# Unrolled loops, row maxima 20 steps ahead of the scores, twelve weight buffers and a shared last stage in an attention and expert layer

**Profile.** How to read it: one execution, slowest core, us unless ns; L and a number is a source line. 1 busy time by engine, 2 the same in 40 slices (tenths; PEclk the granted TensorE clock), 3 DMA queues, 4 the chain that set the end, 5 groups by cost and what they waited for, 6 DMA issues and landing times.

```text
span 1703.1 us, 36927 instructions
## 1 busy us (share of the span) xinstructions
PE 1431.1 (84%) x12032; PEld 672.1 (39%) x12032; DVE 1096.2 (64%) x3118; ACT 742.0 (44%) x1186; POOL 241.1 (14%) x381
## 2 busy tenths in 40 slices
PE   6888999999999899999899999897900099998980
PEld 4451133333333233333333333223700098888870
DVE  5559978778788688778678778201789822222226
ACT  2440045555556455555456556574400044444430
POOL 3332000000000000000000000001300134444440
PEclk9995589999999999999999999998955599999995
DMA  6999500311312212303203200002630069899966
GB/s 211 338 350 280 190 6 5 117 54 46 91 43 73 66 39 74 95 9 91 78 9 91 80 5 5 8 8 72 216 111 0 7 197 255 253 260 255 258 162 203
DMA packets 199015, 200.55 MB, mean 118 GB/s; under 512 B 30320, under 2 KB 188016, under 8 KB 197776
## 3 DMA queue, kind: packets, MB, share of 16 engines
q1 hardware_dynamic: 189648, 186.01, 35.5%
q0 software_dynamic: 9216, 12.59, 4.0%
HBM read 145.56 MB, written 57.14 MB: 119 GB/s over the span
## 4 chain that ended last, share of the span: by engine, by line
PE 52%; DMA 14%; DVE 14%; issue 10%; ACT 6%; POOL 2%; POOLq 0%; SPq 0%; DVEq 0%; ACTq 0%
PE banks L1188 14%; PE banks L1227 14%; PE banks L1238 13%; DMA summed<-y_sb,idx_s 13%; ACT probs L690 5%; PE banks L1202 5%; DVE dump L860 4%; DVE top_i L985 2%; DVE top_v L982 2%; DVE logits L989 2%; POOL parts L569 2%; PE banks L1322 2%; PE banks L1388 2%; DVE mpart L864 1%; PE banks L1250 1%
## 5 line engine op out<-in xcount | busy, mean ns | idle before, releaser
L690 ACT ACTIVATE probs<-banks 128x1024 f32<-128x1024 f32 (+3 forms) x640 | 538.6, 893 | 501.9 <-PE banks L1202 408.7
L860 DVE CUSTOM_DVE_ANT_0 dump<-banks,bq_sb 128x512 f32<-128x512 f32 (+3 forms) x896 | 519.5, 630 | 114.7 <-PE banks L1227 113.4
L1227 PE MATMUL banks<-K,Q 96*128 96x512 bf16 (+3 forms) x1280 | 473.1, 378 | 16.5 <-issue 9.8
L1188 PE MATMUL banks<-Q,K 99*128 99x512 bf16 (+3 forms) x1280 | 402.9, 352 | 19.4 <-ACT probs L690 15.3
L1238 PE MATMUL banks<-probs,Vs 128*32 128x512 f32 (+3 forms) x2560 | 300.3, 541 | 0.2 <-ACT probs L690 0.2
L1227 PEld LDWEIGHTS banks<-K,Q 96*128 96x128 bf16 x1280 | 125.0, 98 | 361.0 <-DVE mpart L860 199.9
L864 DVE TENSOR_REDUCE mpart<-banks 128x1 f32<-128x512 f32 (+3 forms) x384 | 190.1, 551 | 68.0 <-PE banks L1227 67.0
L1388 PE MATMUL banks<-xgT,w_sb 128*128 128x128 f32 x1536 | 198.1, 289 | 1.2 <-DVE xgT L1041 1.2
L1388 PEld LDWEIGHTS banks<-xgT,w_sb 128*128 128x128 f32 x1536 | 189.0, 200 | 10.3 <-issue 10.3
L1188 PEld LDWEIGHTS banks<-Q,K 99*128 99x128 bf16 x1280 | 119.5, 98 | 183.4 <-ACT probs L690 122.5
L749 ACT ACTIVATE hid<-banks,b_c 128x128 f32<-128x128 f32 x384 | 108.4, 372 | 129.6 <-PE banks L1388 129.4
(11 more groups left out here) (131 smaller groups left out, 1043.4 us busy)
## 6 DMA issues: line engine op xcount, KB each, us to landing
w_sb<-L_ffn_W SPq DMA_DIRECT2D x240, 256.0 KB
bq_sb<-bias_wide SPq DMA_DIRECT2D x8, 2048.0 KB, 8.8
Q<-q_split SPq DMA_DIRECT2D x32, 384.0 KB, 3.7
K<-k_split SPq DMA_DIRECT2D x32, 384.0 KB, 4.6
v_groups<-v_st SPq DMA_DIRECT2D x8, 1024.0 KB, 5.9
Vs<-v_groups SPq DMA_DIRECT2D x8, 1024.0 KB, 5.3
q_split<-parts SPq DMA_DIRECT2D x16, 384.0 KB, 4.3
k_split<-parts SPq DMA_DIRECT2D x16, 384.0 KB, 3.5
```

What stands on the lines that cost most here:

```text
L690: nc.scalar.activation(probs[:, kt % 2, half, :, q0:QB], ps[:, 2 * half:2 * half + 2, q0:QB], ACT.Exp).then_inc(s["exp_done"], 1)
L860: V.tensor_tensor_reduce(out=dump[:, place, 0:width], in0=bank[:, 0:width], in1=bq_sb[:, p, h, col:col + width][:, ::-1], scale=1.0, scala ...
L1188: last = mm(ps[:, h, q0:QB], lhsT=Ks[p][0:ROWS + MROWS, h, kt * P:(kt + 1) * P], rhs=Qs[p][0:ROWS + MROWS, h, qb * QB + q0:(qb + 1) * QB], ...
L1227: mm(ring_bank(g - 1, (qb, kt, h))[:, 0:(hi - lo) * P], lhsT=Qs[p][0:ROWS, h, i * P:(i + 1) * P], rhs=Ks[p][0:ROWS, h, lo * P:hi * P], sta ...
```

**Old kernel.**

| quantity | value |
|---|---|
| median of three runs | 1703.63 us |
| profiled execution, its own time | 1704.93 us |
| its span in the trace | 1703.1 us |
| busy: TensorE, VectorE, ScalarE, GpSimd | 84%, 64%, 44%, 14% |
| granted TensorE clock over the span, mean | 0.908 |
| chain that ended last: TensorE, DMA, VectorE, issue | 52%, 14%, 14%, 10% |
| last stage alone, 1668.50 to 1703.10 us: VectorE busy, DMA share | 26.43 us, 0.75 |

**Reference program.**

```python
q = (x @ WQ.T + bQ)...; k = ...; v = ...
scores = jnp.einsum('bhqd,bhkd->bhqk', q, k) / sqrt(16) + rel_bias
attn = softmax(where(causal, scores, -inf)); out = attn @ v
x = layernorm(x + out @ WO.T + bO)
logits = xf @ Wr.T                                  # 4096 x 48
vals, idx = jax.lax.top_k(logits.T, 128)
w = jax.nn.softmax(vals, axis=-1)
xg = xf[idx]
h = gelu(einsum('ecd,esdm->ecsm', xg, W1) + b1)     # S=4, M=256
y = einsum('ecsm,esmk->ecsk', h, W2) + b2
x = layernorm(x + zeros.at[idx].add(y * w))
```

**Modification.** Every loop of the engines is written out. The maxima run 20 steps ahead of the scores instead of 40, and those of a group's fourth unit come in another order. The rows of maxima of the third and fourth unit are turned in the same group, at steps 5 and 21. The expert weights get twelve buffers, nine of them loaded after the first norm, W1 in one DMA per expert with two rows of it per partition; outputs of experts get four buffers instead of two, the gathers run six ahead instead of four, and their index copies go from GpSimd to VectorE. The last stage loads all eight chunks at once, four rows per partition, and most of its normalising goes to ScalarE.

```diff
+WBUF, LOW = 12, 3
+LATER = 8
+GAHEAD = 6
...
+AHEAD = 20
+ROWS_AT = {5: (0, 2), 21: (0, 3), 25: (1, 0), 33: (1, 1)}
+OUT_AT = {1: (-1, 3), 5: (0, 0), 13: (0, 1), 25: (0, 2)}
...
@@ def max_chunk(qb, kt):
-    return (kt % 4, kt // 4) if kt < 4 * qb else (4 * qb + 3 - kt, qb)
+    order = [(j % 4, j // 4) for j in range(4 * qb)] + [(3 - j, qb) for j in range(4)]
+    if qb == NQB - 1:
+        order = order[0:5] + order[13:16] + order[8:12] + order[5:8] + order[12:13]
+    return order[kt]
...
+def max_step(t):
+
+    return ((t + AHEAD) // GROUP_STEPS,) + unit_of_step((t + AHEAD) % GROUP_STEPS)
...
+def has_max(g, t):
+    return not isinstance(g, int) or 0 <= g + max_step(t)[0] < GROUPS
...
+def body_steps(g):
+    return range(GROUP_STEPS - AHEAD if isinstance(g, int) and g < 0 else 0, GROUP_STEPS)
...
@@ def expert_load(sp, e, n):
-            for sl in range(S):
-                sp.dma_start(w1_sb[:, n, sl, :, :],
-                             W1[bass.ds(e, 1), sl].rearrange("e (t p) m -> p (e t) m", p=P)).then_inc(w_loaded[n], 16)
...
+            sp.dma_start(w1_of[n][:, :, :, :], W1[e:e + 1].rearrange("e s (p t) m -> p (e s) t m", p=P)
+                         ).then_inc(w_loaded[n], 16)
...
@@ def phase(g, hg, p):
-                for qb in range(NQB):
-                    if qb == 0:
-                        max_rows(g, p, NQB - 1)
-                        if has_before:
...
-                    else:
-                        if has_next:
-                            max_rows(g + 1, 1 - p, qb - 1)
-                        store_att(g, hg, p, qb - 1)
+                if has_before:
+                    store_att(g - 1, hg - 1 + p, 1 - p, NQB - 1)
...
+                max_rows(g, p, 2)
+                store_att(g, hg, p, 0)
+                store_att(g, hg, p, 1)
                 if has_two_on:
 
                     sp.wait_ge(s["negmax_done"], NQB * g + NQB)
                     load_bias_q(hg + 1, p)
-                    for c in range(4):
+                max_rows(g, p, 3)
+                if has_next:
+                    max_rows(g + 1, 1 - p, 0)
+                store_att(g, hg, p, 2)
+                for c in range(4):
+                    if c == 2 and has_next:
+                        max_rows(g + 1, 1 - p, 1)
+                    if has_two_on:
 
                         sp.wait_ge(s["s_ready"], 2 * (GROUP_STEPS * g + SCORE_STEPS[3] + 4 * c + 4))
                         load_chunk(hg + 1, p, c)
...
-            for n in range(NBUF // 2):
-                expert_load(sp, n, n)
-            max_rows(0, 0, 2)
-            for n in range(NBUF // 2, NBUF):
+            for n in range(LOW):
                 expert_load(sp, n, n)
...
             sp.dma_start(acc_dram[:, :], x1_dram[:, :]).then_inc(s["acc_copied"], 16)
+            for e in range(LOW, WBUF):
+                expert_load(sp, e, e)
...
-            with sp.Fori(0, E // NBUF - 1) as i:
-                for n in range(NBUF):
-                    sp.wait_ge(s["yT_ready"], NBUF * i + n + 1)
-                    expert_load(sp, NBUF * i + NBUF + n, n)
+            for k in range(E - WBUF):
+                sp.wait_ge(s["yT_ready"], k + 1 + LATER * k // (E - WBUF - 1))
+                expert_load(sp, WBUF + k, k % WBUF)
...
+            for c in range(CHUNKS):
+                sp.dma_start(fin[:, c], sum_rows(acc_dram, c)).then_inc(acc_loaded[c], 16)
...
@@ gpsimd
-            def gather(e, n):
-                nc.gpsimd.tensor_copy(idx_c[:, n, :], idx[:, bass.ds(e, 1)]).then_inc(s["idx_copied"], 1)
+            def gather(e, j):
                 hold(pool, s["idx_copied"], e + 1, s["pool_passed"])
...
-            def scatter(e, n, more):
-
-
-                nc.gpsimd.tensor_copy(idx_s[:, n, :], idx[:, bass.ds(e, 1)]).then_inc(s["idx_kept"], 1)
+            def scatter(e, w, more):
+
                 if more:
-                    hold(pool, s["xg_turned"], e + 1, s["pool_passed"])
-                    gather(e + NBUF, n)
-                hold(pool, s["idx_kept"], e + 1, s["pool_passed"])
+                    hold(pool, s["xg_turned"], e + GAHEAD - NBUF + 1, s["pool_passed"])
+                    gather(e + GAHEAD, w + GAHEAD)
                 hold(pool, s["y2_scaled"], e + 1, s["pool_passed"])
                 hold(pool, s["scattered"], 16 * e, s["pool_passed"])
...
@@ scalar
+            def fin_norm(c, pieces):
+                act.wait_ge(s["fin_shift"], c + 1)
+                for v in pieces:
+                    last = nc.scalar.activation(fin[:, c, v], fin[:, c, v], ACT.Identity, bias=fshift[:, c, v:v + 1],
+                                                scale=frstd[:, c, v:v + 1])
+                last.then_inc(s["fin_done"], 1)
...
@@ vector, def scale_y(e, n):
-                if not (isinstance(e, int) and e < 2):
-                    dve.wait_ge(s["scattered"], 16 * (e - 1))
-                V.tensor_scalar(y_sb[:, n % 2], ps[:, 6 + n % 2, 0:D], gate_c[:, n], None, ALU.mult
+                if not (isinstance(e, int) and e < NBUF):
+                    dve.wait_ge(s["scattered"], 16 * (e - NBUF + 1))
+                V.tensor_copy(idx_s[:, n, :], idx[:, bass.ds(e, 1)])
+                V.tensor_scalar(y_sb[:, n], ps[:, 6 + n % 2, 0:D], gate_c[:, n], None, ALU.mult
...
@@ tensor
+            def group_pe(g, p):
+
+                with_scores = not (isinstance(g, int) and g < 0)
+                for t in body_steps(g):
+                    qb, kt = unit_of_step(t)
+                    dg, m_qb, m_kt = max_step(t)
+                    pm = p if dg == 0 else 1 - p
+                    with_max = has_max(g, t)
...
+                    if with_scores and kt == 0:
+                        pe.wait_ge(mrow_loaded[qb], 16 * g + 16)
...
                     for h in range(HG):
...
+                        if with_max and h != 2:
+                            max_scores(g, pm, t, (h - (h == 3),))
+                        if with_scores:
+                            scores(g, p, qb, kt, h)
...
+                    if has_rows(g, t):
+                        dq, q = ROWS_AT[t]
+                        turn_max(g + dq, q, ring_bank(g, ("rows", t)))
...
-            schedule((None, None))
-            schedule((0, 0))
-            with pe.Fori(0, 3) as i:
-                schedule((1 + 2 * i, 1))
-                schedule((2 + 2 * i, 0))
-            schedule((7, 1))
+            group_pe(-1, 1)
+            group_pe(0, 0)
+            for i in range(3):
+                group_pe(1 + 2 * i, 1)
+                group_pe(2 + 2 * i, 0)
+            group_pe(7, 1)
```

More of the change, by code:

```diff
@@ L52 @@
 NBUF = 4
-WLOADS = S + 1
+WBUF, LOW = 12, 3
+LATER = 8
+GAHEAD = 6
+NIDX = 8
+WLOADS = 2
 PAIR = 2 * P
 PAIRS = T // PAIR
-FBUF, FT = 4, 4
+FT = 4
 CHUNKS = TILES // FT
@@ L80, in max_chunk, with unit_of_step, has_rows, has_out @@
 def max_chunk(qb, kt):
-    return (kt % 4, kt // 4) if kt < 4 * qb else (4 * qb + 3 - kt, qb)
-def ring_places(first_rows, rows, first_out, out, has_max, shift):
-    order = []
-    for qb in range(NQB):
[L93 to L99, removed]
+    order = [(j % 4, j // 4) for j in range(4 * qb)] + [(3 - j, qb) for j in range(4)]
+    if qb == NQB - 1:
+        order = order[0:5] + order[13:16] + order[8:12] + order[5:8] + order[12:13]
+    return order[kt]
+def unit_of_step(t):
+    qb = max(q for q in range(NQB) if SCORE_STEPS[q] <= t)
+    return qb, t - SCORE_STEPS[qb]
+def max_step(t):
+    return ((t + AHEAD) // GROUP_STEPS,) + unit_of_step((t + AHEAD) % GROUP_STEPS)
+def has_max(g, t):
+    return not isinstance(g, int) or 0 <= g + max_step(t)[0] < GROUPS
+def has_rows(g, t):
+    return t in ROWS_AT and (not isinstance(g, int) or 0 <= g + ROWS_AT[t][0] < GROUPS)
+def has_out(g, t):
+    return t in OUT_AT and (not isinstance(g, int) or g + OUT_AT[t][0] >= 0)
+def body_steps(g):
+    return range(GROUP_STEPS - AHEAD if isinstance(g, int) and g < 0 else 0, GROUP_STEPS)
+def ring_places(g, shift):
+    order = []
+    for t in body_steps(g):
+        if has_max(g, t):
+            order += [(t, h) for h in range(HG)]
+        if has_rows(g, t):
+            order.append(("rows", t))
+        if g != -1 and has_out(g, t):
+            order.append(("out", t))
     return {key: ((r + shift) % 3, order[r - 3] if r >= 3 else 3 - r) for r, key in enumerate(order)}
[L103 to L106, removed]
+BEFORE = ring_places(-1, 0)
+FIRST = ring_places(0, len(BEFORE))
+STEADY = ring_places(1, 0)
+LAST = ring_places(GROUPS - 1, 0)
 assert (len(BEFORE) + len(FIRST)) % 3 == 0 and len(STEADY) % 3 == 0
@@ L216, in moe_layer @@
             v_st = sp_("v_st", [P, 2, 4, 4, HG, 32], F32)
-        w1_sb = sb("w1_sb", [P, NBUF, S, DT, M], F32)
-        w2_sb = sb("w2_sb", [P, NBUF, S, 2 * KO], F32)
+        w1_of = [sb(f"w1_{w}", [P, S, DT, M], F32) for w in range(LOW)]
+        w2_of = [sb(f"w2_{w}", [P, S, 2 * KO], F32) for w in range(LOW)]
         with ExitStack() as st:
@@ L283, in moe_layer @@
         gate_c = sc("gate_c", [P, NBUF, 1], F32)
```

(227 more changed lines are left out.)

163 lines of the change are left out of this document (53 added, 110 removed).

**Forecast.** VectorE was taken to bound the lone maxima, TensorE the steady groups, and chained scatters the experts. Attention about -29, experts -28, last stage -7, other loops -3 us summed to -67 us, 1637 us; 1600 to 1670 us for 8 in 10.

**After the run.** The edit saved 3.1% of the run time.

The changed kernel took 1652.51 us (median of four runs, 1649.45 to 1657.65) against 1705.62 us before (median of four runs, the three above and one more): a ratio of 0.9691, 95% interval 0.9659 to 0.9723, or 53 us less. The profiled executions span 1647.6 and 1703.1 us, 55.5 us apart.

| stretch, ended by | before, us | after, us |
|---|---|---|
| projections, to the first matmul for maxima | 131.6 | 130.9 |
| maxima alone, to the first exponential | 91.3 | 47.7 |
| attention, to the last exponential | 948.5 | 945.5 |
| projection and norm, to the first search of the top rows | 68.6 | 68.7 |
| choice of the tokens, to the first matmul of an expert | 122.2 | 122.8 |

What follows compares the result with a forecast made beforehand.

Steps and rivals of the forecast that it cites:

- 20 fewer steps with maxima alone: Start of attention, VectorE-bound: maxima 20 steps ahead leave 20 of the 40 lone steps, about -48 us.
- maxima in half of the last group: Last attention group: 20 of its steps carry maxima again, 103.5 us against some 121 for a steady group, +10 us.
- loop turns in the steady groups: Attention: three loop turns of some 4.9 us on TensorE vanish, -13 us.
- rows of the fourth unit come late: Attention: fourth unit's rows queue behind the 2 MB bias load, 3 to 4 us stall in six groups, +22 us.
- experts set by TensorE, not by scatters: Experts: scatters land in about 4.6 us, bringing experts close to TensorE's 5.7 us each, -28 us.
- last norm shared with ScalarE: Last stage, 34.6 us mostly on VectorE: sharing it with ScalarE gives -7 us.
- loops in projections and first norm: Projections and first norm: written-out loops give only -3 us, since DMA holds those stages.

**Why the prediction was right in sum and wrong in two large steps.**

The kernel was forecast at 1637 us, 67 us less, with 1600 to 1670 us as the range; it took 1652.51 us, 53 us less. The cause of the gain is two things of like size. Written-out loops: the kernel before with nothing but its loops written out takes 1672.93 us, 31 us less. And maxima 20 instead of 40 steps ahead of the scores: with 40 put back alone, the changed kernel takes 1680.88 us, 28 us more. The last norm adds 8 us in the trace, and the new form of the weight loads gives some 11 us back; how the last norm's gain divides between ScalarE's share and the loads of all chunks at once was not tried.

| step of the forecast | forecast, us | measured, us |
|---|---|---|
| 20 fewer steps with maxima alone | -48 | -43.6 |
| maxima in half of the last group | +10 | +10.3 |
| loop turns in the steady groups | -13 | -21.7 in the attention stage |
| rows of the fourth unit come late | +22 | about +2.5 |
| other steps of the groups at the shorter distance | 0 | about +5.9 |
| experts set by TensorE, not by scatters | -28 | -1.1 |
| last norm shared with ScalarE | -7 | -7.8 |
| loops in projections and first norm | -3 | -0.6 |

*The lone steps and the last group* were right in kind and near in size, read from the stretch where VectorE was busy for 95 of 102 us and from the difference of a group with maxima to one without. That stretch took in 13.6 us of the projections; from the first matmul for maxima it is 91.3 us, and half of it 45.7 us. Half the difference of the two groups as they were read, 103.5 and 121 us, is 8.8 us and was put at 10.

*The loops* were right in kind and too small. Only the pieces of "issue" on TensorE's chain were counted, and three turns of some 4.9 us were put at 13 us. TensorE's waits in the attention stage of the kernel before have two such turns (us in total, times, longest):

```profile
PE banks L1227 <- issue: 9.8, 2, 5.0
```

A group that holds one of the two took some 127 instead of 120.3 us. Written out, every steady group also falls by another 1.4 us to 118.9 us, and the experts by 8.6 us, where no gap at a turn stood in the chain. The Trainium skill (Runtime: NRT & Kernel Launch, Instruction fetch mechanics) says that a taken branch breaks the sequential prefetch of instructions and stalls the engine when its target lies outside the window of instructions held. The 4.80 and 4.96 us of "issue" at the two turns fit it, but no run separates it from other costs of a turn: written out, the kernel before also has 30574 instructions in its trace instead of 36927. Where the 1.4 us of a group and the 8.6 us of the experts come from was not tried.

*The shorter distance* has a price inside the groups that was not forecast: with the loops written out, the attention stage without its last group's part is 5.9 us longer at 20 steps than at 40, besides the late rows, and 4.3 us longer than in the changed kernel with 40 put back. Where in the steps it arises was not tried.

*The late rows* were expected to stall TensorE by 3 to 4 us in six groups, behind the 2 MB bias load. The load does run ahead of them, but its 8.2 us begin when the maxima are done, and the rows are ready to go only 6.3 us after that, when most of it has passed. In five of the six groups the store lands 0.2 us behind the bias load, so the wait that was forecast is there, and its size was wrong. The issues of the DMA queue in one group of the changed kernel (start us, us, what):

```profile
716.56 0.36 SPq L390 DMA_DIRECT2D bq_sb<-bias_wide  x1
722.90 0.33 SPq L448 DMA_DIRECT2D row_max<-m_rows  x1
724.79 0.71 SPq L451 DMA_DIRECT2D Q<-row_max  x1
```

The store is back after 1.9 us. The unit's first exponential comes 3.6 us later with no stall to be seen: just in time. In two groups of eight the store takes some 3.4 us, and there TensorE stands idle for 1.2 and 1.3 us before its next matmul; the chain shows one of them as 1.27 us of "issue". The load of the rows into Q has no landing in the profile, so that this piece is its wait is read from the order of events.

```profile
486.24 0.57 PE banks L1287 x8
486.81 1.27 issue
488.09 0.39 PE banks L1276
```

*The experts* are the step that failed most: with fewer loads in the stretch a scatter was put at 4.6 us, so that TensorE would set the pace. The mean scatter went from 5.19 to 5.25 us and still sets it. The 1.1 us by which the stage became shorter are less than its loops are worth: with the loops of the kernel before written out and nothing else changed the stage is 297.7 us, so that the changes to the experts, taken together, cost 7.5 us in the traces. That the loads hold the scatters is shown: with the loads after the twelfth expert left out, a scatter takes 3.85 us, the stage 274.5 instead of 305.2 us and the kernel 1622.83 us. But fewer loads did not mean a shorter chain. Fifteen scatters instead of five met next to no load and landed in 3.82 us, while those that met a dense one (the DMA engines over 0.6 busy with loads) went from 5.37 to 6.22 us, because an expert's W1 now comes as one DMA of 1 MB in pieces of 2 KB. Put back to four DMAs of 256 KB in pieces of 1 KB, with the twelve buffers kept, the scatters under a dense load take 5.42 us, the stage 292.8 us, the kernel 1641.78 us; with the pieces alone put back it takes 1648.96 us, no clear difference to the changed kernel. That leaves 7.2 us between one DMA and four with the same pieces, though the intervals of the two ratios to the kernel before overlap a little (0.9645 to 0.9713 and 0.9589 to 0.9656). The Trainium skill (DMA: Bandwidth & Descriptors, Queues, rings and completion order) says that each DMA engine takes turns between the queues by packets, and the runs agree as far as a load in flight stretches a scatter from 3.8 to 5.4 or 6.2 us; why one large DMA stretches it more than four is not shown by any run. Gathers that run six experts ahead are not to blame: with four ahead the kernel takes 1661.78 us, 9 us more than with six.

So it is in part luck that the sum came out within the range, as two errors offset each other: a stall of 22 us that hardly came, and a gain of 28 us that did not come. The loops, worth 31 us over the whole kernel where 16 us were forecast, cover part of the rest.

**What to carry to other kernels.**

Count a loop by a run with it written out, not by the gap at its turn on one chain: here writing all of them out was worth 31 us, three times the 9.8 us of the two gaps. Where a chain of small dependent DMAs sets the pace, judge a bulk load beside it by what it does to one of them while it is in flight (5.4 or 6.2 us for a scatter here), not by its total bytes or its own speed. Work that runs ahead of its consumer costs a lone stretch at the start, so the shortest distance at which its results still arrive in time is the one to look for; here they arrived with almost nothing to spare, and in two groups of eight too late.

**What the runs showed of the hardware that was not expected.**

A loop of ScalarE can load its activation table again at every turn: 12 loads of 1283 ns in the 12 turns of the experts' loop and two in the two turns of the projections' first loop, against one each with the loops written out. The loops of attention and of the first norm show none in their turns; each starts with a table that an earlier load put in place, at 47.2 us in the projections for the first and at 1189.0 us for the second. What the loads cost the kernel was not tried. ScalarE's instructions of this kind in the experts' stage of the kernel before, and then with its loops written out (line, operation, count, busy us, mean ns, idle before):

```profile
L749 ACT ACT_TABLE_LOAD x12 | 15.4, 1283 | 44.4 <-PE banks L1388 44.4
```

```profile
L749 ACT ACT_TABLE_LOAD x1 | 1.3, 1283 | 3.3 <-DVE gate_c L1037 3.3
```

One DMA of 1 MB per expert in pieces of 2 KB was worse for its neighbours than four of 256 KB in pieces of 1 KB with the same bytes, by 10.7 us over the 36 experts whose weights are loaded in that stage.
